# Joint attention weight as two-part products, first convolution tap on ScalarE, step sizes between the convolutions

## The diff under test

The value weights and the summed projection weights are split into tops (ScalarE) and rests (VectorE), and the joint weight's float32 products become two-part products. ScalarE forms the first tap of each convolution. The step sizes are formed between the fourth and fifth convolution, with two more table loads on ScalarE. GpSimd's `decays(0)` waits for the step sizes but no longer for the last convolution's Silu. Five of the eight projection tops lie in the space of `xT_hi` and are made after the last first-stage product.

```diff
@@ GpSimd
             pool.wait_ge(S["a_done"], 1)
+            decays(0)
             pool.wait_ge(S["conv_silu"], NCONV)
-            decays(0)
             skip(0)
@@ ScalarE
+            def top_wv():
+
+                act.wait_ge(S["wv_in"], 16)
+                for i in range(0, NKV, 2):
+                    copy(wv_hi[:, i:i + 2, :], wv[:, i:i + 2, :], "wv_hi")
+
+            def top_wps(start, stop):
+
+                for i in range(start, stop):
+                    act.wait_ge(S[f"wp_added{i // (NKV // 2)}"], 48)
+                    copy(wps_hi[i][:, :], wps[:, i, :], "wps_hi")
+
+            def tap(i):
+
+                act.wait_ge(S["p1_done"], P1_LAST[i] + 1)
+                wait(act, "conv_silu", i - 1)
+                act.activation(acc[i % 2][:, :], xBC[:, i, TAPS - 1:], ACT.Copy, scale=conv_w[:, i, TAPS - 1:TAPS]
+                               ).then_inc(S["conv_tap"], 1)
...
+            tap(0)
+            tap(1)
...
             conv_silu(0)
+            tap(2)
             conv_silu(1)
+            tap(3)
             act.wait_ge(S["p1_mm"], 12)
             hi_win(4)
+            top_wv()
             conv_silu(2)
...
             act.preload_act_table(ACT.Exp)
             act.activation(neg_A[:, :], heads_in[:, 0, :], ACT.Exp).then_inc(S["dt_exp"], 1)
             act.wait_ge(S["dt_v"], 1)
             act.activation(dts[2][:, :, :], dts[1][:, :, :], ACT.Exp, scale=-1.0).then_inc(S["dt_exp"], 1)
+            act.preload_act_table(ACT.Silu)
+            tap(4)
+            z_silu(12)
+            z_silu(13)
+            conv_silu(3)
+            tap(5)
+            z_silu(14)
+            z_silu(15)
+            top_wps(0, SPARE_WPS)
+            z_silu(16)
+            z_silu(17)
+            act.wait_ge(S["p1_mm"], 20)
+            top_wps(SPARE_WPS, NKV)
+            conv_silu(4)
+            z_silu(18)
+            z_silu(19)
+            conv_silu(5)
+
+            act.preload_act_table(ACT.Exp)
             for s in range(2):
                 hi_up("M", s)
@@ VectorE
             def conv(i):
 
-                wait(dve, "conv_silu", i - 1)
+                dve.wait_ge(S["conv_tap"], i + 1)
                 a = acc[i % 2]
-                link(dve.tensor_scalar(a[:, :], xBC[:, i, TAPS - 1:], conv_w[:, i, TAPS - 1:TAPS], None, ALU.mult))
...
+            def rest_wv(p):
+
+                at = slice(2 * p, 2 * p + 2)
+                dve.wait_ge(S["wv_hi"], p + 1)
+                dve.tensor_tensor(wv_lo[:, at, :], wv[:, at, :], wv_hi[:, at, :].bitcast(F32), ALU.subtract
+                                  ).then_inc(S["wv_lo"], 1)
+
+            def rest_wps(start, stop):
+
+                for i in range(start, stop):
+                    dve.wait_ge(S["wps_hi"], i + 1)
+                    dve.tensor_tensor(wps_lo[:, i, :], wps[:, i, :], wps_hi[i][:, :].bitcast(F32), ALU.subtract
+                                      ).then_inc(S["wps_lo"], 1)
...
             conv(2)
+            step_input()
             evac_p1(12)
             evac_p1(13)
             conv(3)
             evac_p1(14)
             evac_p1(15)
+            step_sizes()
+            rest_wv(0)
+            rest_wps(0, 1)
+            evac_p1(16)
+            evac_p1(17)
+            rest_wv(1)
+            rest_wps(1, 2)
             dve.wait_ge(S["p1_done"], 12)
             conv(4)
-            for g in range(16, 20):
-                evac_p1(g)
+            rest_wps(2, 3)
+            evac_p1(18)
+            evac_p1(19)
+            rest_wv(2)
+            rest_wps(3, 5)
+            rest_wv(3)
+            rest_wps(5, 6)
             conv(5)
+            rest_wps(6, NKV)
...
@@ TensorE
-            pe.wait_ge(S["p1_done"], 20)
-            pe.wait_ge(S["wv_in"], 16)
+            pe.wait_ge(S["p1_done"], 18)
             def mix_group(g):
-                if g % (NKV // 2) == 0:
-                    pe.wait_ge(S[f"wp_added{g // (NKV // 2)}"], 48)
+                pe.wait_ge(S["wv_lo"], g // 2 + 1)
+                pe.wait_ge(S["wps_lo"], g + 1)
                 for n in range(KD):
-                    ins = pe.matmul(bank[MIX_BANKS[n]][:, :], wv[:, g, n * P:(n + 1) * P], wps[:, g, :],
-                                    start=(g == 0), stop=(g == NKV - 1))
+                    at = slice(n * P, (n + 1) * P)
+                    ins = mm3(bank[MIX_BANKS[n]][:, :], wv_hi[:, g, at], wv_lo[:, g, at], wps_hi[g][:, :], wps_lo[:, g, :],
+                              g == 0, g == NKV - 1)
                     if g == NKV - 1:
                         ins.then_inc(S["mix_mm"], 1)
```

More of the change, by code:

```diff
@@ L35 @@
 MIX_BANKS = (3, 4, 5, 7)
+SPARE_WPS = 3
 NKV = 8
@@ L141 @@
 PIECES = 5
+P1_LAST = [max(g for g, (piece, half, f) in enumerate(P1) if 2 * piece + f == i) for i in range(NCONV)]
 P1_BANKS = (0, 1, 2, 3, 6, 7, 0, 1) + (2, 3, 0, 1) * 3
@@ L212, in build_program @@
     xT_lo, _ = place("xT_lo", [KD, T], F32R)
+    mix_at = here[0]
     mix, _ = place("mix", [KD, D])
@@ L270, in build_program @@
     acc[1], e = place("acc1", [T], at=e)
+    wv_at = e
     wv, e = place("wv", [NKV, D], at=e)
+    wps_at = e
     wps, e = place("wps", [NKV, D], at=e)
@@ L275, in build_program @@
     x_f, _ = place("x_f", [KD, T], at=xT_lo_at)
+    wv_hi, _ = place("wv_hi", [NKV, D], F32R, at=mix_at)
+    wv_lo, _ = place("wv_lo", [NKV, D], F32R, at=wv_at)
+    wps_lo, _ = place("wps_lo", [NKV, D], F32R, at=wps_at)
+    wps_hi = []
+    for i in range(NKV):
+        if i < SPARE_WPS:
+            w, e_mix = place(f"wps_hi{i}", [D], F32R, at=e_mix)
+        else:
+            w, _ = place(f"wps_hi{i}", [D], F32R, at=xT_hi_at + (i - SPARE_WPS) * D * 4)
+        wps_hi.append(w)
     atri, e = place("atri", [2 * NH, P], F32R, at=e_z)
@@ L334, in build_program @@
     names = """small_in ln1_in xT_in0 xT_in1 xT_in2 xT_in3 x1_hi x1_lo r1_done diag_done r1_mm r1_row x_in0 x_in1 x_in2 x_in3 lat_in wv_in gains_in
-        raw_in0 raw_in1 raw_in2 raw_in3 w_hi0 w_hi1 w_hi2 w_hi3 w_lo0 w_lo1 w_lo2 w_lo3 wp_first wp_added0 wp_added1
+        raw_in0 raw_in1 raw_in2 raw_in3 w_hi0 w_hi1 w_hi2 w_hi3 w_lo0 w_lo1 w_lo2 w_lo3 wp_first wp_added0 wp_added1 wv_hi wv_lo wps_hi wps_lo
         consts pads small_split dve_step pool_step
         xn_done tr_mm xT_hi_done xT_lo_done
-        ex_hi ex_lo e2_mm e2_hi e2_lo xl_mm xl_hi xl_lo p1_mm p1_done conv_done conv_silu dtT_mm dtT_done dt_mm dt_v dt_exp
+        ex_hi ex_lo e2_mm e2_hi e2_lo xl_mm xl_hi xl_lo p1_mm p1_done conv_tap conv_done conv_silu dtT_mm dtT_done dt_mm dt_v dt_exp
         a_done end_mm end_exp mix_mm mix_done
@@ L803, in _ @@
             hi_win(3)
+            act.wait_ge(S["small_in"], 16 * 5)
+            tap(0)
+            tap(1)
             for half in range(2):
@@ L806, in _ @@
                 copy(xn[half][0:2 * NH, :], bank[6 + half][0:2 * NH, :], "dtT_done")
-            act.wait_ge(S["small_in"], 16 * 5)
             conv_silu(0)
+            tap(2)
             conv_silu(1)
+            tap(3)
             act.wait_ge(S["p1_mm"], 12)
             hi_win(4)
+            top_wv()
             conv_silu(2)
[L813 to L818, removed]
-            for g in range(16, 20):
-                z_silu(g)
-            conv_silu(5)
             act.preload_act_table(ACT.Exp)
@@ new lines, in _, with step_input @@
+            v, av, e_, s_, s2, pw = dts
+            def step_input():
+                dve.wait_ge(S["dt_mm"], 1)
+                dve.wait_ge(S["r1_done"], 2)
+                link(dve.tensor_tensor(v[:, :, :], bank[6][:, 0:32].rearrange("p (c h) -> p c h", c=NT),
+                                       ry[:, :].unsqueeze(2).to_broadcast([P, NT, NH]), ALU.mult))
+                link(dve.tensor_tensor(v[:, :, :], v[:, :, :],
+                                       heads_in[:, 2, :].unsqueeze(1).to_broadcast([P, NT, NH]), ALU.add))
+                dve.scalar_tensor_tensor(out=av[:, :, :], in0=v[:, :, :], scalar=-1.0, in1=v[:, :, :],
+                                         op0=ALU.mult, op1=ALU.max).then_inc(S["dt_v"], 1)
@@ new lines, in step_sizes @@
+            def step_sizes():
+                dve.wait_ge(S["dt_exp"], 2)
+                link(dve.tensor_scalar(s_[:, :, :], e_[:, :, :], 2.0, None, ALU.add))
+                link(dve.reciprocal(s2[:, :, :], s_[:, :, :]))
+                link(dve.tensor_tensor(s_[:, :, :], e_[:, :, :], s2[:, :, :], ALU.mult))
+                link(dve.tensor_tensor(s2[:, :, :], s_[:, :, :], s_[:, :, :], ALU.mult))
+                link(dve.tensor_scalar(pw[:, :, :], s2[:, :, :], 1.0 / 15, None, ALU.mult))
+                for m in (13, 11, 9, 7, 5, 3):
+                    link(dve.scalar_tensor_tensor(out=pw[:, :, :], in0=pw[:, :, :], scalar=1.0 / m, in1=s2[:, :, :],
+                                                  op0=ALU.add, op1=ALU.mult))
+                link(dve.scalar_tensor_tensor(out=pw[:, :, :], in0=pw[:, :, :], scalar=1.0, in1=s_[:, :, :],
+                                              op0=ALU.add, op1=ALU.mult))
```

(21 more changed lines are left out.)

## The computation

```python
zxbcdt = x @ w_in.T                       # z, then x, B, C (six tiles of 128 features), then dt
conv = conv_general_dilated(xBC, conv_w)  # four taps for each feature, causal
xBC = silu(conv + conv_b)
dt = softplus(dt + dt_bias)               # "step sizes"; A = -exp(A_log); decays come from dt * A
...
S, B, H = tokens.shape                    # here S = 1: each softmax is over one entry
out = einsum('bhst,bhtd->bhsd', attn, v)
return einsum('sbe,he->sbh', out, weight_proj)
```

## Baseline

| | |
|---|---|
| median of 3 runs | 729.16 us (728.72 to 729.95) |
| the profiled execution: time, span | 729.14 us, 727.3 us |
| TensorE busy | 698.0 us, 96% |
| VectorE, ScalarE, GpSimd busy | 433.1, 295.9, 337.9 us |
| TensorE's granted clock | 0.99 of full speed |
| the joint weight's matmul entries | 64 (two for each of 32 float32 products), last start 103.0 us |
| one small step-size operation on VectorE | 0.19 us, next start 0.23 us later where nothing else runs |
| VectorE, the first tap of one convolution | 0.75 us |

### Its profile

How to read it: one execution, slowest core, us unless ns; L and a number is a source line. 1 busy time by engine, 2 the same in 40 slices (tenths; PEclk the granted TensorE clock), 3 DMA queues, 4 the chain that set the end, 5 groups by cost and what they waited for, 6 DMA issues and landing times.

```text
span 727.3 us, 8586 instructions
## 1 busy us (share of the span) xinstructions
PE 698.0 (96%) x3090; PEld 553.5 (76%) x3090; DVE 433.1 (60%) x785; ACT 295.9 (41%) x497; POOL 337.9 (46%) x279
## 2 busy tenths in 40 slices
PE   5999999999999999999999999999999999999990
PEld 4778447778878888888888878888888887888870
DVE  6688726997596443434465597343447764443497
ACT  4323256743342443524535243452553455303223
POOL 1110338863888574784540496566633014501521
PEclk9999999999999999999999999999999999999996
DMA  8997001000201110201200210210120003000002
GB/s 319 368 246 182 0 27 62 0 1 1 87 29 52 50 59 30 101 31 59 87 30 1 85 31 31 68 63 29 45 87 30 0 1 115 32 1 30 0 30 87
DMA packets 17177, 46.99 MB, mean 65 GB/s; under 512 B 2288, under 2 KB 2544, under 8 KB 16112
## 3 DMA queue, kind: packets, MB, share of 16 engines
q1 hardware_dynamic: 16272, 40.16, 15.7%
q0 software_dynamic: 864, 6.29, 4.2%
HBM read 44.35 MB, written 2.10 MB: 64 GB/s over the span
## 4 chain that ended last, share of the span: by engine, by line
PE 86%; DVE 8%; issue 2%; ACT 2%; POOL 1%; DMA 0%; ACTq 0%; POOLq 0%; DVEq 0%; SPq 0%
PE bank L1713 25%; PE bank L1715 25%; PE bank L1714 25%; PE bank L1797 4%; PE bank L1735 2%; DVE rest L1490 1%; PE bank L1822 1%; DVE rb L1642 1%; PE bank L1848 1%; PE bank L1846 1%; POOL rb L625 1%; DVE stat L1175 1%; PE bank L1854 1%; PE bank L1771 1%; PE bank L1764 1%
## 5 line engine op out<-in xcount | busy, mean ns | idle before, releaser
L1713 PE MATMUL bank<-xT_hi,up_hi 128*128 128x512 f32 x390 | 155.2, 398 | 8.7 <-DVE xT_lo L1237 7.9
L1715 PE MATMUL bank<-xT_hi,up_lo 128*128 128x512 f32 x390 | 153.1, 393 | 0.0
L1714 PE MATMUL bank<-xT_lo,up_hi 128*128 128x512 f32 x390 | 152.9, 392 | 0.0
L506 POOL TENSOR_TENSOR up_lo<-raw,up_hi 128x1024 fp32r<-128x1024 f32 (+1 forms) x35 | 75.4, 2160 | 154.8 <-ACT up_hi L716 154.8
L618 POOL TENSOR_TENSOR h_lo<-hT,h_hi 128x1024 fp32r<-128x1024 f32 (+3 forms) x46 | 86.7, 1911 | 76.4 <-ACT h_hi L716 76.4
L1713 PE MATMUL bank<-wd_hi,h_hi 128*128 128x512 f32 x264 | 103.8, 393 | 1.1 <-DVE rb L1642 1.0
L1715 PE MATMUL bank<-wd_hi,h_lo 128*128 128x512 f32 x264 | 103.0, 390 | 0.0
L1714 PE MATMUL bank<-wd_lo,h_hi 128*128 128x512 f32 x264 | 102.9, 390 | 0.0
L1713 PEld LDWEIGHTS bank<-xT_hi,up_hi 128*128 128x128 f32 x390 | 73.9, 190 | 26.3 <-DVE up_lo L1230 7.8
L1715 PEld LDWEIGHTS bank<-xT_hi,up_lo 128*128 128x128 f32 x390 | 73.8, 189 | 16.1
L1714 PEld LDWEIGHTS bank<-xT_lo,up_hi 128*128 128x128 f32 x390 | 73.9, 189 | 16.0 <-issue 0.5
(11 more groups left out here) (228 smaller groups left out, 1332.5 us busy)
## 6 DMA issues: line engine op xcount, KB each, us to landing
raw<-in_up_M SPq DMA_DIRECT2D x14, 512.0 KB, 3.2
wps<-in_wp POOLq DMA_DIRECT2D x6, 1024.0 KB, 12.2
raw<-in_up_F SPq DMA_DIRECT2D x11, 512.0 KB, 3.3
raw<-in_down_M SPq DMA_DIRECT2D x6, 512.0 KB, 3.5
raw<-in_w_in SPq DMA_DIRECT2D x5, 512.0 KB, 9.0
raw<-in_down_F SPq DMA_DIRECT2D x5, 512.0 KB, 3.5
raw<-in_up_E SPq DMA_DIRECT2D x10, 256.0 KB, 2.7
x_f<-in_xT SPq DMA_DIRECT2D x4, 512.0 KB, 7.1
```

The source lines that it names most:

```text
L506: pool.tensor_tensor(dst, src, hi.bitcast(F32), ALU.subtract).then_inc(S[f"w_lo{slot}"], 1)
L1713: pe.matmul(out, s_hi, m_hi, start=first, stop=False, skip_group_check=onto)
L1714: pe.matmul(out, s_hi, m_lo, start=False, stop=False, skip_group_check=onto)
L1715: return pe.matmul(out, s_lo, m_hi, start=False, stop=last, skip_group_check=onto)
```

## Expected

TensorE was taken to set the pace: 6.6 us leaving its path would give 722.6 us, but a wait of some 3.2 us for GpSimd's decays leaves a net gain of 3.4 us: 725.8 us, 8 in 10 between 722.8 and 728.8 us.

## Timing with the edit

Change in run time: -0.61%.

The changed kernel took 724.82 us (median of 8 executions, 724.23 to 727.93) against 729.45 us before (8 executions, 728.22 to 732.88): a ratio of 0.9939, 95% interval 0.9917 to 0.996. By the ratio that is 4.4 us less; the medians lie 4.6 us apart. The profiled execution took 724.54 us.

What follows compares the result with a forecast made beforehand.

Steps and rivals of the forecast that it cites:

- terms of VectorE's load: On VectorE: loses six first taps of 0.75 us, gains four rests of about 1.2 us and eight of about 0.65 us.
- 6.6 us leave the path: TensorE's joint weight: seven groups fall from 24.4 to 19.3 us, the eighth gives 0.7 us, the earlier start 0.8 us.
- wait for GpSimd's first decays: TensorE reaches the decays at 93.7 us, GpSimd has them near 97 us: a wait of some 3.2 us.
- The last convolution was put at 86 us: On VectorE: the last convolution ends about 86 us instead of 78.2 us.
- the 7.3 us from its Silu to the end of the MLP rests: Behind the last convolution's Silu, a table load and the first two MLP weights' tops and rests end 7.3 us later.
- The count: Along VectorE's program from the sixteenth evacuation near 63 us to the last convolution's end at about 86 us.
- a rest at about 1.2 and 0.65 us: On VectorE: four rests of about 1.2 us and eight of about 0.65 us, most ahead of the last convolution.
- the wait for the last z: Between first stage and joint weight TensorE waits 0.70 us; no longer waiting for the last two evacuations gives 0.8 us.

## Review

### Why the prediction was right

725.8 us was forecast, between 722.8 and 728.8 us; 724.82 us was measured.

**The main cause.** The joint attention weight's 32 products lie on TensorE's path, and each fell from 0.87 us (two passes 0.435 us apart, in float32) to 0.69 us (three passes 0.23 us apart, each operand in two parts: a rounded top and the rest). That took the first 24 of them from 20.87 to 16.61 us. With the float32 products put back, and all else left as changed, the kernel took 728.29 us, a ratio of 0.9993 (0.9982 to 1.0005) to the kernel before: what is left of the gain cannot be told from nothing. The Trainium skill, page "FP8 and Floating Point Precision", section "TensorE Precision Notes", says that a true float32 product takes four passes through the array, one for each pair of a high and a low part; the trace agrees nearly, with 0.87 us for such a product against 0.23 us for one fp32r pass, 3.8 times.

**The two moves are what lets it pay.** The two moves are the convolutions' first taps on ScalarE and the step sizes between the fourth and fifth convolution. The prediction counted them as terms of VectorE's load, and did not say that the change would lose without them. It would: with the first taps back on VectorE and the step sizes back behind the last convolution the two-part products took 730.92 us, 1.003 of the kernel before (1.002 to 1.0041), TensorE waiting 6.62 us for the step sizes. TensorE's clock fell to half during this wait, which cost some 2.3 us more; by this estimate the products alone would without the fall bring about nothing rather than a loss. With the step sizes alone put back it was 731.43 us (a wait of 5.08 us and some 2.0 us for the clock), with the taps alone 728.57 us (the wait for GpSimd's decays 2.4 us longer and some 1.2 us for the clock).

The step sizes' place is worth so much for two reasons. They now fill idle time: with them out of the way VectorE stood idle for 1.29 and 1.03 us, and the last convolution ended only 1.3 us sooner after the first stage, TensorE's products for the mixer's features (11.0 us behind the start of its last pass in place of 12.3), though between the convolutions the operations from the sixteenth evacuation to the last of them take 3.9 us. And behind the last convolution they take far longer, 11.1 us from its end to the end of the last of them: they wait there for ScalarE's Silu, table load and Exp, and GpSimd's rests of MLP weights beside them stretched one of their operations from 0.18 to 2.37 us and the next six from 1.32 to 3.40 us.

**Where the rest of the gain went.** The sum had 6.6 us leave the path and about 3.2 us come back as a wait for GpSimd's first decays, since these stand behind the first two MLP weights' rests, and those behind the last convolution's Silu. The chain of waits after the change runs just so. With the decays put ahead of those rests, the joint weight was done 25.6 us after the first stage in place of 27.6 us; the median of that kernel, 724.27 and 725.50 us in two series, was hardly better. In both of its profiled executions the clock fell in the last layer, which took 1.6 us back; why it falls there more often in this kernel is open.

**The step that was off** is the size of that wait: 3.2 us forecast, 1.72 us measured. The last convolution was put at 86 us and ended at 84.43 us; the 7.3 us from its Silu to the end of the MLP rests held (7.2 us, 85.6 to 92.8). The count began at VectorE's evacuation of the sixteenth of the 20 feature groups, and that ended at 62.4 us and not near 63 us. And the count along VectorE's program took a rest at about 1.2 and 0.65 us, where an evacuation's row has about 0.7 us; back to back the rests follow each other every 1.14 and 0.60 us and the evacuations every 0.60 us, since a row's duration overlaps the next row's start. Over the ten rests and four evacuations between, that is an estimate of about 0.9 us (4 x 0.06 + 6 x 0.05 + 4 x 0.1), and with the 0.6 us before it nearly all of the 1.6 us.

From the last first-stage pass to the joint weight's evacuation the account is: 5.7 us less up to the first chunk's first transpose (25.8 to 20.1 us, with the wait for the last z that went away), 2.0 us more from there to the eighth group (1.8 to 3.8 us, the wait and behind it a first pass that adds 0.50 us to the chain and not 0.23 us), 0.4 us less for the eighth group and its evacuation (4.2 to 3.8 us), where ScalarE's four copies, 1.95 us in a row, now end later than TensorE. That makes 4.2 us where 3.4 us were forecast: 6.1 us left the path, against 6.6 us in the sum, and 2.0 us came back, against 3.2 us. The other 0.4 us of the span were there ahead of the changed code, and no part of the forecast: at 24 us the profiled execution was already 0.42 us early.

### What to carry to other kernels

Splitting a float32 product into three passes paid here, on the engine that is bound, only with room on the engine that makes the rests; the moves that make that room gained at most 0.9 us without the split, and with it they were the whole gain, so such changes are to be costed together. Look behind the delayed engine at what is queued in program order: here GpSimd's first decays, whose input was ready at 66.2 us, and the buffer that they write at 76.3 us, began at 92.8 us. For a count along a busy engine, take the distance between the starts of rows, not their durations.

### What the runs showed of the hardware

TensorE's granted clock went to half not only in a long wait. It stayed at 1.00 through the changed kernel's idle 1.72 us and fell, to 0.50, during waits of 4.08, 5.08 and 6.62 us, while TensorE still stood idle; after the wait of 5.08 us the joint weight's passes stood 0.42 us or more apart for 3.1 us. It also fell with no idle time to speak of, behind sixteen products of 8 columns that take 1.95 us, in the last layer of both profiled executions with the decays put first: eight times in a row in one of them the next pass then came 0.42 us later and not 0.23 us, some 1.5 us lost, and the same products in the other profiled executions left it at 1.00. In the first stage it fell the same way behind sixteen products of 4 columns that take 1.94 us, in three of the profiled executions (with the float32 products put back, with the two-part products alone, and in the first of the two with the decays put first); each of these was the slowest of its series. In the other five it did not fall there. The two levels are 2.4 and 1.2 GHz. The Trainium skill, page "TensorE: Matmul & The Clock Gate", section "Part 1: The HAM clock gate", says that the gate in front of the array gives it one of these two levels and none between; the windows' 1.00 and 0.50 agree, and values between them stand where a window spans the change.

VectorE and GpSimd slowed each other. While GpSimd formed the first decays beside VectorE's rests, its four operations took 5.25 us in place of 2.33 us, and two of the rests 2.12 us in place of 1.29 us. With the step sizes behind the last convolution, one of their operations of 32 columns took 2.37 us, beside a GpSimd rest of about 2.34 us, in place of 0.18 us. The Trainium skill, page "SBUF — State Buffer", section "SBUF: two separate sides", says that a VectorE operation in a two-port mode, or with two SBUF inputs beside a GpSimd operation that reads SBUF, shares a pair of ports with GpSimd: whichever starts first has the pair for its whole instruction, and the other blocks. The 2.37 us operation agrees: it started 0.06 us behind the GpSimd rest and ended about when that did; it has one input, and the trace does not show whether it ran in such a mode.
